# Cross-attention scores by keys: one 512-column shift product per head ahead of both key halves

### What is the reference?

```python
q = x1 @ Wq
k, v = jnp.split(x2 @ Wkv, 2, axis=-1)
q, k, v = map(_split_heads, (q, k, v))
attn = jnp.einsum('bhid,bhjd->bhij', q, k) * SCALE
attn = jax.nn.softmax(attn, axis=-1)
out = jnp.einsum('bhij,bhjd->bhid', attn, v)
out = out.transpose(0, 2, 1, 3).reshape(b, l, h * d)
return out @ Wo + bo
```

### What was edited?

The shift product is made once for each head over all 512 columns of the bank, with `shiftT` read twice through a broadcast axis, and it opens the bank (`start=True`). The f32 products of both key halves are then added to it. The products of keys and queries, their number and their order of key halves stay. The count of bf16 shift products falls from 512 of 256 columns to 256 of 512 columns. Nothing else in the program is touched.

```diff
                     if n >= 2:
                         pe.wait_ge(a.probs, at(i, 16, n - 1))
+                    for r, b in both:
+                        mm(bank(b), W["selx"][r, t, :], shiftT[r, :].unsqueeze(1).to_broadcast([64, TT, T]),
+                           start=True, stop=False)
                     for kt in range(TT):
                         for r, b in both:
-                            mm(ps[:, b, kt * T:(kt + 1) * T], KT2[r, t, kt * P:(kt + 1) * P], QT2[r, t, :],
-                               start=True, stop=False)
-                        for r, b in both:
-                            last = mm(ps[:, b, kt * T:(kt + 1) * T], W["selx"][r, t, :], shiftT[r, :], start=False, stop=True)
+                            last = mm(ps[:, b, kt * T:(kt + 1) * T], KT2[r, t, kt * P:(kt + 1) * P], QT2[r, t, :],
+                                      start=False, stop=kt == TT - 1)
                             if kt == TT - 1:
                                 last.then_inc(a.sT_ps, 1)
```

### Where does the old version spend its time?

The page is one execution under the profiler, slowest core; times in us unless marked ns, Lnnn a source line. Parts: engine busy times, 40 slices in busy tenths (PEclk is TensorE's granted clock), DMA queues, the critical chain, the costliest instruction groups (busy, mean ns, idle before and its releaser), DMA issues.

```text
span 3699.6 us, 59631 instructions
## 1 busy us (share of the span) xinstructions
PE 3146.5 (85%) x22658; PEld 2231.3 (60%) x22658; DVE 2772.8 (75%) x4915; ACT 2089.9 (56%) x4816; POOL 923.8 (25%) x740
## 2 busy tenths in 40 slices
PE   2568989898898989889898988989899898989877
PEld 1245656666565666656666665666666566666555
DVE  4677796878779697877969778796877879687522
ACT  2346656565665656556565655656565565656332
POOL 1414041231404123140412314031231503223000
PEclk8679999999999999999999999999999999999988
DMA  5212141421314142231413213141321414132110
GB/s 190 87 50 87 40 153 53 140 83 65 125 48 156 53 138 84 68 120 49 155 53 136 86 54 135 49 153 56 136 87 46 143 49 153 56 128 88 53 39 18
DMA packets 208286, 338.71 MB, mean 92 GB/s; under 512 B 24480, under 2 KB 177568, under 8 KB 193280
## 3 DMA queue, kind: packets, MB, share of 16 engines
q1 hardware_dynamic: 208000, 334.90, 26.5%
HBM read 311.75 MB, written 20.97 MB: 90 GB/s over the span
## 4 chain that ended last, share of the span: by engine, by line
PE 55%; DVE 27%; ACT 12%; issue 5%; POOL 0%; SPq 0%; DMA 0%; DVEq 0%; ACTq 0%
PE ps L636 6%; DVE nm L1567 6%; PE ps L888 4%; PE ps L617 3%; PE ps L754 3%; PE ps L848 3%; PE ps L834 3%; PE ps L803 3%; PE ps L869 3%; PE ps L789 3%; PE ps L779 3%; PE ps L556 3%; PE ps L648 2%; DVE region_x L1544 2%; DVE rmax L1672 2%
## 5 line engine op out<-in xcount | busy, mean ns | idle before, releaser
L1331 POOL TENSOR_TENSOR region_x<-region_x 128x512 f32<-128x512 f32 x512 | 645.3, 1274 | 249.9 <-DVE region_x L1544 247.8
L1544 DVE TENSOR_TENSOR_SCAN region_x<-ps,region_x 128x512 f32<-128x512 f32 x512 | 615.5, 1213 | 56.8 <-ACT ps L1070 54.3
L1070 ACT ACTIVATE ps<-region_x,aneg 128x255 f32<-128x255 f32 x1024 | 441.8, 471 | 299.3 <-DVE region_x L1544 173.2
L1311 POOL TENSOR_TENSOR region_x<-region_x 128x512 f32<-128x512 f32 x96 | 121.8, 1268 | 1210.5 <-ACT region_x L1018 1205.5
L1323 POOL TENSOR_TENSOR region_x<-region_x 128x512 f32<-128x512 f32 x128 | 162.4, 1269 | 996.2 <-DVE region_x L1524 734.3
L1567 DVE TENSOR_REDUCE nm<-ps 128x4 f32<-128x1024 f32 x256 | 307.5, 1222 | 47.3 <-PE ps L617 41.8
L888 PE MATMUL ps<-xTy,wide 128*128 128x256 f32 x1280 | 318.0, 399 | 1.6 <-DVE region_y L1731 1.4
L1219 ACT ACTIVATE region_y<-ps,rmax 128x256 f32<-128x256 f32 x512 | 236.0, 494 | 104.4 <-DVE rmax L1672 104.4
L1524 DVE TENSOR_TENSOR region_x<-region_x,ps 128x512 f32<-128x512 f32 x384 | 254.3, 666 | 17.3 <-PE ps L556 16.6
L888 PEld LDWEIGHTS ps<-xTy,wide 128*128 128x128 f32 x1280 | 245.1, 198 | 36.2 <-DVE region_y L1731 1.7
L1111 ACT ACTIVATE region_y<-ps 128x512 f32<-128x512 f32 x256 | 142.8, 594 | 218.3 <-PE ps L636 218.3
(11 more groups left out here) (251 smaller groups left out, 6765.6 us busy)
## 6 DMA issues: line engine op xcount, KB each, us to landing
region_x<-rows_of_dt SPq DMA_DIRECT2D x1024, 128.0 KB, 2.9
wide<-in_wgate SPq DMA_DIRECT2D x16, 1280.0 KB, 8.4
wide<-in_wup SPq DMA_DIRECT2D x16, 1280.0 KB, 11.1
down<-in_wmoe SPq DMA_DIRECT2D x16, 1280.0 KB, 5.5
wide<-in_wq SPq DMA_DIRECT2D x16, 1024.0 KB, 6.2
wide<-in_wk SPq DMA_DIRECT2D x16, 1024.0 KB, 8.2
wide<-in_wv SPq DMA_DIRECT2D x16, 1024.0 KB, 10.7
down<-in_wo SPq DMA_DIRECT2D x16, 1024.0 KB, 13.7
```

The lines of the kernel that those rows point to most:

```text
L1070: last = f(ps[:, 1 + 2 * (k % 2), half * T + 1:(half + 1) * T], dt_rep[k % SLOTS][:, 1:T], ACT.Exp, scale=aneg[:, k, half:half + 1])
L1331: nc.gpsimd.tensor_tensor(hbuf[k % HSLOTS], hbuf[k % HSLOTS], csb, ALU.mult).then_inc(hc_ready, 1)
L1544: nc.vector.tensor_tensor_scan(flat(hbuf[k % HSLOTS]), ps[:, 1 + 2 * (k % 2), :], flat(hbuf[k % HSLOTS]), 0.0, ALU.mult, ALU.add).then_inc ...
```

### How fast was the old version?

| what | value |
|---|---|
| median of 3 runs | 3688.69 us (3685.52 to 3695.85) |
| the profiled execution's own time | 3701.36 us |
| its span | 3699.6 us |
| TensorE matmul busy | 3146.5 us (85%), 22658 instructions |
| TensorE weight load busy | 2231.3 us (60%) |
| VectorE busy | 2772.8 us (75%) |
| ScalarE busy | 2089.9 us (56%) |
| mean granted TensorE clock | 0.953 |
| chain that ended last | PE 55%, DVE 27%, ACT 12%, issue 5% |

### Did it help?

About level: a run takes 0.40% less time than it did.

| | kernel before | changed kernel |
|---|---|---|
| median of 13 runs each | 3694.99 us (3683.04 to 3705.10) | 3678.29 us (3671.97 to 3690.97) |
| ratio, 95% interval | | 0.9960 (0.9946 to 0.9974) |
| span of the profiled execution | 3699.6 us | 3683.9 us |
| its mean granted TensorE clock | 0.953 | 0.959 |
| TensorE matmul busy | 3146.5 us, 22658 instructions | 3118.5 us, 22402 |

The account below looks back on a forecast made before the run. TensorE was taken to set the pace at the scores. About 0.1 us at each of 80 to 110 entries made 8 to 11 us, some three quarters lasting: 7 to 8 us, so 3681 us, 0.2% faster, within 3672 to 3692 us.

Parts of the forecast that it names:

- the sum: Whole kernel: 8 to 11 us saved on TensorE, of which 7 to 8 us reach the end.
- The entries: Scores reached by TensorE idle or from full-height work: bf16 weights first save about 0.1 us each time.
- the same 1.08 us: Scores, lines 834 and 837: TensorE's cost for a pair of heads, 1.08 us, stays unchanged.
- The number of entries: Scores: an estimated 80 to 110 of the 128 groups are entered idle or from full-height work.
- 75 idle records of line 834: Scores: taken to mean that TensorE had been idle before 75 of the 128 groups.
- three quarters of the gain: Share of TensorE's 8 to 11 us reaching the end; the rest lost where the next piece waits for VectorE or ScalarE.
- The way to the other side: After each of 128 groups, next weights exposed by 0.11 us, entry gaining nothing: about 14 us more, 3703 us; slower by over 0.3%: 0.11.

### Why was the prediction right, and where it missed?

**The direction and the range held, the sum held only in part.** The forecast was 0.2% faster, 7 to 8 us, with a range of 3672 to 3692 us. Measured were 0.4%, 14.8 us (9.6 to 20), with a median of 3678.29 us; the forecast had given 0.28 to a gain of over 0.3% and 0.61 to less. That the median lies within 3 us of the forecast 3681 us is luck in part: 3681 was counted from 3688.69 us, the median of three runs of the kernel before, where 13 runs gave 3694.99, and the gain was twice the forecast one. The entries gave some 5 us, and the larger part, some 9 us, came from a granted clock that the forecast left out.

**Cause, the smaller part: shorter entries, shown.** The forecast said that a pair of heads costs the same 1.08 us and that only the entry gets cheaper, by about 0.1 us, because bf16 weights are loaded in the open (with no columns of TensorE running over the load) in place of f32 weights. The traces show 1.08 us in both, and 1.28 against 1.18 us where TensorE comes from full-height work. There the first weight load starts only with the first product, and one load takes 187 ns with f32 and 94 ns with bf16 weights. With the order changed alone, and as many products and weight loads as before, the kernel took 3680.11 us, ratio 0.9962 (0.9944 to 0.9979). With the count halved but the shift products last, it took 3693.72 us, ratio 0.9988 (0.9972 to 1.0005). The halved count is worth 0.05 us a sequence (45.27 against 45.32 us for the stretch with the scores by keys).

**The number of entries was too high.** The forecast took 80 to 110 of the 128 pairs as entered idle or from full-height work, and counted on three quarters of the gain. It read 75 idle records of line 834 as TensorE standing idle, and added entries from full-height work on top. But TensorE's matmuls were idle before that line only four times, 2.4 us in all; the other records are pauses of the weight loads, four in nearly every sequence, and they are the entries from full-height work themselves, so that these were counted twice. So the entries are 68: four in each of 15 sequences, and all eight in the last, where no other stream runs beside it and three of the pairs follow an idle stretch. Of these, 51 give time that lasts: the last three pairs of each of 14 sequences, one in the fifteenth (two others there only lengthen a wait for ScalarE or gain nothing), and the eight of the last. The direct gain is 14 x 0.32 us, measured, plus an estimate of 0.1 and 0.8 us for the last two sequences at full clock, from 0.1 us for each entry: 5.4 us, where 7 to 8 us were forecast.

**Main cause, which the forecast left out: the granted clock.** 14.8 - 5.4 = 9 us (4 to 15) come from places the change does not touch. The mean granted clock rose from 0.9550 (35 runs before) to 0.9605 (13 runs). In the profiled executions 14 sequences became 18.4 us shorter, with 4.5 us of it from the entries, and the time lost in short dips to half clock fell from 68.2 to 46.0 us. That this follows from the new code in the last three of the eight pairs of heads of each sequence is shown: with it in those pairs alone the kernel took 3683.69 us at a clock of 0.9591, and with the order changed and the count kept the clock was 0.9599, but with the count halved and no entry shortened it was 0.9556. That it hangs on the time saved there is shown for about half of it: with 0.32 us of extra products put back into those pairs, in the new order, the kernel took 3691.70 us at 0.9575. The saved time alone is not enough: with 0.32 us of columns left out of the old order, the clock stayed at 0.9552 and the kernel at 3694.93 us, as new dips came behind a wait of 1.75 us in 6 of 14 sequences.

How three entries do it is shown only in part. The dips begin at a few places of a sequence, and with their number one sequence after another repeats the same length: with the order changed alone most sequences take 215.0 us, with the count halved alone 216.5 to 218.5 us, and the direct difference between those is 0.3 us. The profiled execution of each kernel is one sample of this. What remains open is which piece of TensorE's work decides each dip, whether the order of the products has a part of its own in it, and whether another change of 0.3 us a sequence would win or lose by it.

The Trainium skill, "TensorE: Matmul & The Clock Gate", section "A second HAM failure mode: psum-queue depth-cycling", tells of a kernel in which short and frequent idle gaps between groups of matmuls made the clock swing between its two levels. The traces agree: the granted clock is 1.00 or 0.50 (the levels of 2.4 and 1.2 GHz), the dips to 0.50 lie mostly in the part of a sequence where TensorE waits again and again for VectorE and ScalarE (clock 0.91 in 30 us before, 0.94 after), and in these two kernels none of the first 14 sequences has one in the scores' stretch with few waits.

**The way to the other side did not occur.** It was feared that the f32 products at the end of a pair would leave the next piece's weights in the open, 14 us in all. Line 636 follows such a pair 0.86 us after the first f32 product, with its eight records in 1.03 us, as it did behind the short bf16 product before. Where full-height work follows, line 506 starts 0.96 us after the first f32 product: this exit costs 0.1 us, and it did so before (0.20 us behind the start of the last shift product, against 0.11 us where line 636 follows).

### What carries over to other kernels?

Look at what TensorE did before the first product of a group: behind full-height work or an idle stretch the first weights are loaded in the open, so let the group open with the smallest weights and put the wide ones behind its columns. Count such entries in the timeline of one period (an idle record of a line can belong to its weight loads and not to its matmuls), and strike out those whose successor waits for another engine. Where the granted clock dips here and there, a small change in timing can move it by more than its own size (here 9 us beside 5.4 us), so read the clock of many runs before the time of a small change is put down to instructions.

### What did the runs show of the hardware?

- Opening with f32 weights of 64 rows costs about 0.10 us more than opening with bf16 weights when TensorE comes from full-height work; behind half-height work without a pause both cost nothing that can be seen (0.22 + 0.86 us against 2 x 0.54 us). Behind 0.68 us of idle time in the last sequence, at half clock, the f32 opening took 1.02 us to the shift product, against 0.85 us for the second key half.
- A bf16 product of 512 columns costs what two of 256 cost: with the order the same, the halved count gave 0.05 us in eight pairs.
- With 0.107 us of columns dropped three times a sequence, the granted clock of a 46.9 us stretch was 0.96 in 6 of 14 sequences, and the stretch was 1.3 us longer than with the columns in (45.59 us, clock 1.00).
- Less matmul busy time is not less time: the two lines' records fell by 45 us where the entries gave 5.4 us.
